# A three-layer interaction tower in fp32: the rolled input of layer 0 loaded in four pieces, and a second buffer for its unrolled input

**Profiler page.** The page is one execution under the profiler, slowest core; times in us unless marked ns, Lnnn a source line. Parts: engine busy times, 40 slices in busy tenths (PEclk is TensorE's granted clock), DMA queues, the critical chain, the costliest instruction groups (busy, mean ns, idle before and its releaser), DMA issues.

```text
span 2883.2 us, 27344 instructions
## 1 busy us (share of the span) xinstructions
PE 2582.9 (90%) x7872; PEld 1489.1 (52%) x7872; DVE 2213.1 (77%) x1999; ACT 1100.9 (38%) x1284; POOL 1746.4 (61%) x1262
## 2 busy tenths in 40 slices
PE   0388899989989998989989998999999899999999
PEld 0245555555555555555555555555555555555543
DVE  0467787878878887878878887888888788799960
ACT  0233343433444344434444443444334333444432
POOL 5556676666667667666757766675766666544410
PEclk9989999999999999999999999999999999999999
DMA  6766576787757676876666687766657877676520
GB/s 168 193 165 176 154 227 161 190 183 179 209 155 220 179 195 161 200 192 177 192 203 197 159 202 184 172 180 204 218 159 190 182 174 185 187 224 193 174 58 0
DMA packets 299436, 513.30 MB, mean 178 GB/s; under 512 B 28410, under 2 KB 64239, under 8 KB 299405
## 3 DMA queue, kind: packets, MB, share of 16 engines
q1 hardware_dynamic: 278476, 505.82, 63.1%
q0 software_dynamic: 20928, 7.12, 3.1%
HBM read 489.11 MB, written 32.06 MB: 181 GB/s over the span
## 4 chain that ended last, share of the span: by engine, by line
PE 40%; POOL 22%; DMA 19%; issue 7%; ACT 2%; DVE 2%; SPq 2%; POOLq 0%; ACTq 0%; DVEq 0%
PE z L831 20%; DMA xroll<-x_transposed 19%; POOL emb L425 9%; POOL sprod L456 9%; PE z L797 6%; PE z L799 5%; PE z L798 5%; POOL p_lo L462 4%; DVE p_lo L715 2%; SPq L285 1%; ACT p_hi L581 1%; PE z L854 1%; PE z L928 1%; ACT p_hi L564 1%; PE z L916 0%
## 5 line engine op out<-in xcount | busy, mean ns | idle before, releaser
L831 PE MATMUL z<-prod,w 128*128 128x512 f32 (+1 forms) x2816 | 1361.5, 610 | 0.0
L715 DVE TENSOR_TENSOR p_lo<-sprod,p_hi 128x1024 fp32r<-128x1024 f32 x576 | 705.3, 1224 | 414.3 <-ACT p_hi L581 413.2
L797 PE MATMUL z<-p_hi,w_hi 128*128 128x512 f32 (+1 forms) x1536 | 821.5, 535 | 216.1 <-DVE p_lo L715 182.1
L581 ACT ACTIVATE p_hi<-sprod 128x1024 fp32r<-128x1024 f32 x576 | 587.9, 1021 | 837.6 <-DVE sprod L704 828.9
L831 PEld LDWEIGHTS z<-prod,w 128*128 128x128 f32 (+1 forms) x2816 | 540.2, 195 | 509.7 <-issue 452.9
L704 DVE TENSOR_TENSOR prod<-z,xbc 128x1024 f32<-128x1024 f32 (+1 forms) x704 | 781.5, 1118 | 0.0
L704 DVE TENSOR_TENSOR sprod<-z,xbc 128x1024 f32<-128x1024 f32 x576 | 709.5, 1232 | 63.1 <-ACT z L548 40.4
L425 POOL DMA_INDIRECT emb<-tbl,idx x624 | 595.2, 954 | 213.0 <-issue 171.8
L456 POOL TENSOR_TENSOR sprod<-x,xroll 120x1024 f32<-120x1024 f32 x189 | 450.0, 2381 | 421.8 <-DMA xroll<-x_transposed 416.5
L462 POOL TENSOR_TENSOR p_lo<-sprod,p_hi 120x1024 fp32r<-120x1024 f32 x189 | 449.0, 2376 | 324.3 <-ACT p_hi L564 323.5
L799 PE MATMUL z<-p_hi,w_lo 128*128 128x512 f32 (+1 forms) x1536 | 624.9, 407 | 0.0
(11 more groups left out here) (51 smaller groups left out, 471.0 us busy)
## 6 DMA issues: line engine op xcount, KB each, us to landing
xbc<-x_transposed SPq DMA_DIRECT2D x192, 768.0 KB, 13.7
xroll<-x_transposed SPq DMA_DIRECT2D x64, 1792.0 KB
xbc<-x_transposed SPq DMA_DIRECT2D x192, 512.0 KB, 14.4
xbc<-x_transposed SPq DMA_DIRECT2D x64, 1024.0 KB, 13.3
x_transposed<-xT SPq DMA_DIRECT2D x64, 312.0 KB
xbc<-x_transposed SPq DMA_DIRECT2D x64, 256.0 KB, 15.7
x<-x_transposed SPq DMA_DIRECT2D x192, 80.0 KB
emb<-tbl,idx POOLq DMA_INDIRECT x624
```

Source lines behind the costliest of these rows:

```text
L581: nc.scalar.activation(p_hi[:, u.buf, :, :], sprod[:, :, :], ACT.Copy).then_inc(hi_ready, 1)
L715: nc.vector.tensor_tensor(p_lo[:, u.buf, :, :], sprod[:, :, :], p_hi[:, u.buf, :, :], ALU.subtract).then_inc(lo_ready, 1)
L797: nc.tensor.matmul(out, w_hi, hi, start=start, stop=False)
L831: last = nc.tensor.matmul(z[:, :], w[n][r, ch - SPLIT_CHUNKS[n], :], prod[r, u.buf, j, :], start=start, stop=stop)
```

**Old kernel.**

- time, median of 3 runs: 2890.38 us (2888.23 to 2895.29)
- the profiled execution: 2884.86 us, its span 2883.2 us
- TensorE busy: 2582.9 us (90%), 7872 matmuls
- VectorE, GpSimd, ScalarE busy: 2213.1 us (77%), 1746.4 us (61%), 1100.9 us (38%)
- mean granted clock of TensorE: 0.966
- matmuls of the tiles: L831 2816, L797, L798 and L799 1536 each, L854 64, transposes at L791 128: 7616, or 119 for each of 64 tiles
- chain that ended last, by engine: PE 40%, POOL 22%, DMA 19%, issue 7%, others 2% or less each
- the DMA in that chain: the load of xroll, 19%
- first and last start of a split product of layer 0 on GpSimd (L456): 127.7 and 2710.8 us
- DMA: 513.30 MB, mean 178 GB/s; queue of the loads busy 63.1% of 16 engines' span

**Task.**

```python
e = jnp.stack([tbl_f[ids[:, f]] for f in range(39)], axis=1)      # (2048, 39, 16)
xk, direct = e, []
for idx, (W, b) in enumerate(((w0, b0), (w1, b1), (w2, b2))):     # W: (39, 39 or 64, 128)
    z = relu(jnp.einsum('bhd,bkd,hks->bsd', e, xk, W) + b[None, :, None])
    if idx != 2:
        xk = z[:, :64, :]
        direct.append(z[:, 64:, :])
    else:
        direct.append(z)
z = jnp.sum(jnp.concatenate(direct, axis=1), axis=-1)             # (2048, 256)
h = relu(jnp.concatenate([z, dense_ctx], axis=1) @ W_top1 + b_top1)
h = relu(h @ W_top2 + b_top2)
y = h @ W_top3                                                    # (2048, 1)
```

**Patch.** The load of `xroll` becomes four loads, one for each unit of layer 0, with a semaphore each; the load of a unit for the next tile is issued when that unit's product has read the buffer. The products wait for their own unit's load. `x3` gets a second buffer, and its loads are issued without a wait of their own. The place of the four loads among the others in SyncE's order is new: units 0 and 1 stand ahead of the early part of `xbc`, units 3 and 2 between its early and late parts. What is computed is the same.

```diff
--- before.py
+++ after.py
@@ -115,7 +115,7 @@
         emb = sb("emb", [P, FIELDS, DIM])
         xT = sb("xT", [2 * FIELDS, DIM * P // 2])
 
-        x3 = sb("x3", [P, COLS])
+        x3 = sb("x3", [P, 2, COLS])
         xroll = sb("xroll", [P, C0, COLS])
         xbc = sb("xbc", [P, 2, C1, COLS])
         prod0 = sb("prod0", [P, 1, COLS])
@@ -176,7 +176,8 @@
         direct_read = [sem("direct0_read"), sem("direct1_read")]
         xT_ready = sem("xT_ready")
         xT_saved = sem("xT_saved")
-        l0_in = sem("l0_in")
+        x3_in = [sem("x3_in0"), sem("x3_in1")]
+        unit0_in = [sem(f"unit0_in{k}") for k in range(len(UNITS0))]
         early_in = [sem("early_in0"), sem("early_in1")]
         late_in = [sem("late_in0"), sem("late_in1")]
         sprod0_ready = sem("sprod0_ready")
@@ -209,7 +210,7 @@
 
         block = ctx.enter_context(nc.Block())
 
-        L0_LOADS = U0 + 1
+        X3_LOADS = U0
         EARLY_LOADS = len([*pieces(0, LATE.start), *pieces(LATE.stop, C1)])
         LATE_LOADS = len([*pieces(LATE.start, LATE.stop)])
         XT_HALVES = 2
@@ -279,14 +280,27 @@
         def _(sp):
             row = DIM * P
 
-            def load_l0(i, t):
+            def load_x3(i, t):
 
                 for u in range(U0):
-                    sp.dma_start(x3[u * U0_ROWS:(u + 1) * U0_ROWS, :],
-                                 x_dram[i, 0:U0_ROWS, t * COLS:(t + 1) * COLS]).then_inc(l0_in, 16)
-                first = x_dram[i, 0:1, t * COLS:(t + 1) * COLS]
-                rolled = bass.AP(first.tensor, first.offset, [[row, P], [U0 * row, C0], [1, COLS]])
-                sp.dma_start(xroll[:, :, :], rolled).then_inc(l0_in, 16)
+                    sp.dma_start(x3[u * U0_ROWS:(u + 1) * U0_ROWS, t % 2, :],
+                                 x_dram[i, 0:U0_ROWS, t * COLS:(t + 1) * COLS]).then_inc(x3_in[t % 2], 16)
+
+            def load_unit0(i, t, k):
+
+                _, c, n, _ = UNITS0[k]
+                first = x_dram[i, U0 * c:U0 * c + 1, t * COLS:(t + 1) * COLS]
+                rolled = bass.AP(first.tensor, first.offset, [[row, P], [U0 * row, n], [1, COLS]])
+                sp.dma_start(xroll[:, c:c + n, :], rolled).then_inc(unit0_in[k], 16)
+
+            def refill_units0(g, i, t, units):
+
+                for k in units:
+                    if UNITS0[k][0]:
+                        sp.wait_ge(sprod0_ready, S0 * g + k + 1)
+                    else:
+                        sp.wait_ge(prod0_ready, g + 1)
+                    load_unit0(i + (t + 1) // TILES, (t + 1) % TILES, k)
 
             def load_xbc(i, t, chunks, loaded):
 
@@ -346,16 +360,19 @@
                                          rolled).then_inc(w_in, 16)
             save_rows(0)
             sp.wait_ge(xT_saved, XT_SAVES * 16)
-            load_l0(0, 0)
+            load_x3(0, 0)
+            for k in (0, 3, 1, 2):
+                load_unit0(0, 0, k)
             load_early(0, 0)
-            sp.wait_ge(sprod0_ready, S0)
-            load_l0(0, 1)
             load_late(0, 0)
+            load_x3(0, 1)
+            refill_units0(0, 0, 0, (0, 3, 1, 2))
             sp.wait_ge(w_lo_ready, 3)
             load_early(0, 1)
-            sp.wait_ge(sprod0_ready, 2 * S0)
-            load_l0(0, 2)
+            load_x3(0, 2)
+            refill_units0(1, 0, 1, (0, 1))
             load_late(0, 1)
+            refill_units0(1, 0, 1, (3, 2))
 
             def step(i, t, fetch, last):
                 g = i * TILES + t
@@ -366,13 +383,15 @@
                         save_rows(i + 1)
                     sp.wait_ge(xT_saved, (i + 2) * XT_SAVES * 16)
                 if not (last and t + 3 >= TILES):
-                    sp.wait_ge(sprod0_ready, S0 * (g + 3))
-                    load_l0(i + (t + 3) // TILES, (t + 3) % TILES)
+                    load_x3(i + (t + 3) // TILES, (t + 3) % TILES)
+                    refill_units0(g + 2, i, t + 2, (0, 1))
                 if not (last and t + 2 >= TILES):
                     sp.wait_ge(plain_ready, done(L, g, 0))
                     load_early(i + (t + 2) // TILES, (t + 2) % TILES)
                 if t == 0 and turn(i) == 0 and not last:
                     save_rows(i + 1)
+                if not (last and t + 3 >= TILES):
+                    refill_units0(g + 2, i, t + 2, (3, 2))
                 if not (last and t + 2 >= TILES):
                     sp.wait_ge(plain_ready, done(L, g, 0, 1, 2))
                     load_late(i + (t + 2) // TILES, (t + 2) % TILES)
@@ -449,11 +468,14 @@
 
             LAST_TILE = (d01[:, TILES - 1, :], d2[:, (TILES - 1) % 2, :])
 
-            def layer0(g, t, before_low=None, between=None):
+            def layer0(i, t, before_low=None, between=None):
+                g = i * TILES + t
 
                 def multiply(out, k, ready):
                     _, c, n, _ = UNITS0[k]
-                    nc.gpsimd.tensor_tensor(out[0:R0, 0:n, :], x3[0:R0, :].unsqueeze(1).to_broadcast([R0, n, COLS]),
+                    pool.wait_ge(unit0_in[k], (g + 1) * 16)
+                    nc.gpsimd.tensor_tensor(out[0:R0, 0:n, :],
+                                            x3[0:R0, t % 2, :].unsqueeze(1).to_broadcast([R0, n, COLS]),
                                             xroll[0:R0, c:c + n, :], ALU.mult).then_inc(ready, 1)
 
                 def subtract_high(k):
@@ -462,8 +484,7 @@
                     nc.gpsimd.tensor_tensor(p0_lo[0:R0, buf0(t, k), :, :], sprod0[0:R0, :, :],
                                             p0_hi[0:R0, buf0(t, k), :, :], ALU.subtract).then_inc(lo0_ready, 1)
 
-                pool.wait_ge(l0_in, (g + 1) * L0_LOADS * 16)
-
+                pool.wait_ge(x3_in[t % 2], (i * (TILES // 2) + t // 2 + 1) * X3_LOADS * 16)
                 pool.wait_ge(lo0_ready, S0 * g)
                 multiply(sprod0, 0, sprod0_ready)
                 subtract_high(0)
@@ -508,7 +529,7 @@
                         filler = fetch_rows if fetch and t > turn(i) else None
                         if t == 0 and not before:
                             filler = lambda: gather(range(BLOCK1[0], BLOCK1[1]))
-                        layer0(i * TILES + t + 2, t + 2, filler, sums)
+                        layer0(i, t + 2, filler, sums)
                     if t == 0 and not before:
                         gather(range(BLOCK1[1], FIELDS))
                     if fetch and t == turn(i):
@@ -520,7 +541,7 @@
             pool.wait_ge(transposed, XT_HALVES)
             pool.wait_ge(idx_in, 32)
             gather(range(BLOCK1[0]))
-            layer0(1, 1)
+            layer0(0, 1)
 
             body(0, False, True, False)
             with pool.Fori(1, BLOCKS - 2) as i:
@@ -751,7 +772,9 @@
 
                 def multiply0(out, k, ready):
                     _, c, n, _ = UNITS0[k]
-                    nc.vector.tensor_tensor(out[0:R0, 0:n, :], x3[0:R0, :].unsqueeze(1).to_broadcast([R0, n, COLS]),
+                    dve.wait_ge(unit0_in[k], 16)
+                    nc.vector.tensor_tensor(out[0:R0, 0:n, :],
+                                            x3[0:R0, 0, :].unsqueeze(1).to_broadcast([R0, n, COLS]),
                                             xroll[0:R0, c:c + n, :], ALU.mult).then_inc(ready, 1)
 
                 def subtract_high0(k):
@@ -761,7 +784,7 @@
                     nc.vector.tensor_tensor(p0_lo[0:R0, buf0(0, k), :, :], sprod0[0:R0, :, :],
                                             p0_hi[0:R0, buf0(0, k), :, :], ALU.subtract).then_inc(lo0_ready, 1)
 
-                dve.wait_ge(l0_in, L0_LOADS * 16)
+                dve.wait_ge(x3_in[0], X3_LOADS * 16)
                 multiply0(sprod0, 0, sprod0_ready)
                 multiply0(prod0, 3, prod0_ready)
                 for k in range(S0):
```

**Predicted.** With nearly all of GpSimd's load wait gone, TensorE was to bound at 37.3 us a tile, saving 260 us; with 30 us kept back, 2890 - 230 = 2660 us, range 2600 to 2765.

**After the run.** Faster: a run takes 8.4% less time than it did.

The changed kernel takes 2648.81 us (median of 4 runs, 2648.55 to 2649.33) against 2892.11 us for the kernel before in the runs beside it: the ratio is 0.916, with a 95% interval of 0.9144 to 0.9175. The profiled execution's span fell from 2883.2 to 2647.1 us, by 236.1 us.

A forecast was written before the change was run, and what follows sets the result against it.

The forecast's parts named there:

- GpSimd's round sets the pace: GpSimd's loop over tiles of layer 0: 34.3 us of work become a 44.7 us round, as the next product waits for xroll.
- Nearly all of the 416.5 us of load wait goes: On GpSimd in layer 0: nearly all 416.5 us of load wait vanish, and the round falls to about 34.3 or 35.5 us.
- TensorE then bounds at 37.3 us a tile: TensorE, running a tile's 119 matmuls without gaps at granted clock 1.00, takes 37.3 us a tile and becomes the bound.
- 62 tiles of 41.5 us save 260 us: On TensorE, 62 tiles each lose 4.2 us, 260 us in all: 182 us idle time, the rest a higher clock.
- 30 us kept back for stalls of VectorE at the late half of xbc: Reserve of 30 us for leftover stalls at the load of xbc's late half, as more transfers now start beside it.
- what in the change ends the wait: Loads of units 0 and 1 go out right after their products, some 25 us ahead of the end of GpSimd's round.
- the other load: The load of x3 for GpSimd's layer 0, said to be freed by x3's second buffer; no size of its own given.
- x3's second buffer as a detail: In layer 0 on GpSimd, x3's second buffer was said only to free the other load; no separate saving was given.

**Why the prediction was right, and the steps that were not.**

The forecast was 2660 us, with a range of 2600 to 2765; 2648.81 us were measured, 0.916 (0.9144 to 0.9175) of the time before.

The main cause of the gain is this. In the kernel before, GpSimd's round for one tile of layer 0 (34.3 us of products, subtractions and gathers, and then a wait of up to 13.3 us for one load of 1.79 MB that could start only after the last product) was 44.7 us in a tile with twelve gathers, longer than the 37.3 us that TensorE needs for a tile. The cut of that load into four lets the next first product go 6 to 7 us after the first issue in place of 14, the round falls below TensorE's, and TensorE runs nearly without gaps. The cut alone, with nothing sent earlier and x3 in one buffer, gave 2679.6 us, 0.9281 (0.9253 to 0.931) of the time before: 212 of the 243 us that the whole change gains.

Point by point:

- *GpSimd's round sets the pace, and the load wait costs time as a term of it.* Right, and shown from both sides. With the big load untouched and 8 of 12 gathers left out of most tiles, the kernel before took 2682.35 us although GpSimd still waited 392.7 us for the load. With all loads early and 9.61 us of products that nothing reads added to each tile on GpSimd, the changed kernel took 3080.2 us (one run each).
- *Nearly all of the 416.5 us of load wait goes.* Right: 21.6 us are left, and the round of GpSimd that was 44.7 us is 37.3 us, of which 4.09 us are a wait for ScalarE.
- *TensorE then bounds at 37.3 us a tile, 62 tiles of 41.5 us save 260 us.* Right as to the floor: a stretch of 300 us of the changed kernel holds 962 matmuls at a granted clock of 1.00, 37.1 us for a tile's 119. The span fell by 236.1 us: 156.1 us of idle time and 80.0 us of busy time of the same 7872 matmuls. The split was forecast as 182 us of idle time and the rest, 78 us, from the clock. The 260 us were 20 too many: from the first to the last split product of layer 0 on GpSimd the time fell from 2583.1 (127.7 to 2710.8) to 2342.9 us (133.7 to 2476.6), by 240.2 us. The first tiles did not reach the floor: between 130 and 300 us TensorE was idle for 17.8 us, at a granted clock of 0.90 to 0.98.
- *30 us kept back for stalls of VectorE at the late half of xbc, as more transfers start beside it.* This reason came true once: VectorE waited for xbc a single time, 12.5 us in the first 300 us, and from 300 to 2470 us TensorE was idle for 7.4 us in all. The sum came out near by luck in part, as a reserve that was hardly needed stood against a floor put 20 us too high. Such stalls do come where the pieces are sent together ahead of xbc: 35.0 us with all four sent after the last product, 51.8 us with x3 in one buffer too and its loads ahead of theirs.
- *The step that was wrong: what in the change ends the wait.* The prediction put it to sending the loads of units 0 and 1 right after their products, some 25 us ahead of the round's end, with the second buffer of x3 freeing "the other load" as a detail. The runs show another order. In the round that was read, SyncE sent the two loads only behind loads of xbc and x3, at 1418.66 us, 20.3 us ahead of the next first product, and even this lead is hardly needed. With the same four pieces all sent after the last product, as late as the whole load was, and x3 in two buffers, the kernel took 2660.46 us, 0.9207 (0.9176 to 0.9238): the early sending is worth 11.7 us of the 243. What pays is that the first product needs two of the load's seven chunks and that these are first in the queue. The round was held against no wait at all, and not against the 3 us by which TensorE's 37.3 us stand above GpSimd's 34.3: a wait shorter than that costs next to nothing, and with all four pieces sent late it was 2.48 us in the round that was read.
- *x3's second buffer as a detail.* Alone it gave 2820.58 us, 0.9758 (0.9732 to 0.9784), where the load wait fell from 416.5 to 359.2 us. Beside the cut (2679.6 against 2660.46 us) it is worth 19 us. And once the pieces are sent early and stand in SyncE's order, x3 must not come behind them: with x3 in one buffer and its loads behind the last two pieces, the kernel took 2942.18 us, slower than before, and GpSimd waited 471.6 us for three loads of 80 KB. The contributions do not add up, since each counts only as far as the round stands above TensorE's.

Not settled: how the 71 us of x3's second buffer alone divide between a shorter queue ahead of xroll and the 1.05 us of x3's issues; the load wait accounts for 57 of them. How much of the 11.7 us of the early sending is GpSimd's wait for xroll and how much VectorE's for xbc is open too. It also was not tried whether one buffer for x3 with its loads ahead of the two last pieces would do as well as two.

**What to carry to other kernels.**

Ask of a serial wait not how long it is but by how much the round that holds it stands above the round of the engine that bounds next; here a wait of 10.4 us had to lose only some 7.4 us, and cutting the load so that the first consumer needs two sevenths of it did nearly all of that, before anything was issued earlier. A load that is cut must have every other input of its first consumer ahead of it in the queue: the smallest input, placed last, took the whole gain and more. The pieces also stand ahead of someone else's load, here VectorE's xbc. When a gap on TensorE goes, count the clock too: a third of this gain was the same matmuls running faster.

**What the runs showed of the hardware.**

The granted clock of TensorE follows its gaps, and falls to the lower of its two levels for a while. The kernel before around one gap, TensorE's timeline and two windows:

```profile
1453.95 0.40 PE L799 MATMUL z<-p_hi,w_lo 128*128 128x512 f32 x1
1454.19 1.88 PE L831 MATMUL z<-prod,w 128*128 128x512 f32 x4
1462.37 0.80 PE L797 MATMUL z<-p_hi,w_hi 128*128 128x512 f32 x1 [6.30 <-DVE p_lo L715]
1462.96 0.63 PE L798 MATMUL z<-p_lo,w_hi 128*128 128x512 f32 x1
1463.38 0.63 PE L799 MATMUL z<-p_hi,w_lo 128*128 128x512 f32 x1
1463.81 0.63 PE L797 MATMUL z<-p_hi,w_hi 128*128 128x512 f32 x1
```

```profile
1460.00:1465.00 5.00, 2.63 (x6) 2.17 (x7) 3.91 (x4) 3.04 (x5) 4.70 (x2) 0.56 0.28 104
1465.00:1470.00 5.00, 5.00 (x10) 2.15 (x9) 4.97 (x5) 1.02 (x1) 3.85 (x5) 0.75 0.78 222
1470.00:1475.00 5.00, 5.00 (x17) 3.02 (x16) 2.12 (x3) 3.28 (x5) 3.78 (x4) 1.00 0.73 208
```

After 6.30 us of idle time the fp32r matmuls start 0.42 to 0.43 us apart (1463.38 to 1463.81), where they had started 0.23 us apart: about 1.2 GHz in place of 2.4. The granted clock is 0.56 and then 0.75 in the next windows and 1.00 again from 1470. Shorter idle times did not do that: in the windows of 1500 to 1502.5 and 1502.5 to 1505 us TensorE of the kernel before was idle for 0.15 and 0.53 us in all, at a granted clock of 1.00. Over whole kernels the order is the same in the table of the experiments: the more TensorE waits, the lower the mean clock, from 25.6 us and 0.995 to 342.6 us and 0.943. The Trainium skill, in "TensorE: Matmul & The Clock Gate", section "Why this matters for your kernels", asks that TensorE be kept free of idle gaps between bursts of matmuls, as an idle stretch puts it back to half rate; the trace agrees, with the 6.30 us gap above.

The time of a load from issue to its consumer's start went up with what the DMA engines moved meanwhile, and so with its own size, with what stood ahead of it in SyncE's queue, and in part with what was issued behind it:

| load | its size | time to its consumer's start, us | moved meanwhile |
|---|---|---|---|
| unit 0's piece, first of four | 0.5 MB | 6.1 | 1.1 MB |
| x3, then unit 0's piece, both first | 0.24 and 0.5 MB | 6.7 | 1.2 MB |
| x3 behind two pieces of xroll and xbc's early part | 0.24 MB | 12.2 | 2.5 MB |
| xroll whole, behind x3 | 1.79 MB | 14.2 | 3.7 MB |

The last column is the rate of the window (181, 177, 205 and 263 GB/s) times its length. In the last row about half of what moved was not xroll's. All of it went over SyncE's queue, and besides some of x3 only loads of xbc, issued right behind xroll from 1442.82 us on, were under way there, so the order of issue did not keep them out of its way. How the engines shared the two was not looked into.
